# Four networks in one kernel: another order ahead of the loop, and the last batch in two halves

## Chip, core and metric

The kernel runs on one core of a Trainium2 chip. The metric is the device time of one execution in microseconds (us).

## What is computed

Four layers with a residual sum after each, on x of 8 batches of 128 rows and 512 columns. Layers 0, 1 and 3 are a product with a 512x512 weight plus a low-rank adapter that the batch chooses; layer 2 is attention with 32 query heads, 8 key heads, rotary positions and a key and value cache of 512 rows read by page.

```
x = x + L0(x)     # base + 2 * gated low-rank, top 2 of 8 by router
x = x + L1(x)     # base + 0.5 * low-rank
q, k = rope(rmsnorm(x Wq)), rope(rmsnorm(x Wk));  v = x Wv
scores = q [cache_k, k]^T * scale, masked past the batch's length
x = x + softmax(scores) [cache_v, v] Wo
x = x + x W3 + b3 + 2 * (x A3) B3
```

## The kernel before

All engines have an order written out by hand; semaphores join them. Every fp32 product is three matmuls (`matmul3`, lines 78 to 80) of high and low parts in fp32r; ACT makes the high part by a copy, DVE or POOL the low part by a subtraction. So each tensor that PE multiplies is split first: x, the keys (`kT`), the queries (`qT`), the new keys (`knT`), the values, the probabilities, the weights.

The program has three parts. **Ahead of the loop** (`beginning` on each engine), layers 0 and 1 run batch by batch in `slot(k)`; then the first attention step starts while batch 7 is still in layer 1. **The loop** takes 64 steps (8 key heads x 8 batches); `over_steps` runs step 1 to 3 and the last ones unrolled. One step has scores, softmax, product with v and the product with Wo, and the projections of the next step beside them. **The ending** does layer 3: `last_times_w`, `last_times_b` on PE, `last_add` on DVE, a store of each batch on SP.

What matters around the change:
- *Weight pieces.* The next head's weights come in pieces of 128x640 through one buffer, Wraw: `load_piece` on SP (line 364), `w_high_part` on ACT (826), `split_piece` on POOL (162); each load waits for the split of the piece before it. Pieces 0 to 7 of head 0 come earlier (`load_first_piece`), piece 8 is `NPIECE`, piece 9 is `AHEAD`.
- *Gathers.* POOL gathers a chunk of the cache by page into a buffer (`gather_chunk`, 570), SP stores it re-ordered in DRAM (`store_chunk`, 386), from where `load_kT` (400) and `load_v` (409) read a step's keys and values. From chunk 8 on there is one buffer, so a gather waits for the store of the one before it. The chunk of step n + 10 (`LEAD`) is gathered in step n.
- *Keys of the step.* `k_rope_mults` and `q_rope_mults` (DVE, 1069), `k_rope_sums` and `q_rope_sums` (POOL, 578 and 579), `norms` (POOL, 595 and 598), `k_norm` (DVE, 1090), `kn_transpose` (PE, 1478), `knT` (ACT 815, DVE 1105). `kv` (ACT, 797 and 798) copies v and squares k, `q_squares` (789) squares q. The tables for the rotary products are made on POOL (703).
- *Softmax.* `mask_max` (DVE, 1114), `negative_max` (1123), `exp` (ACT, 831), `inverse` (DVE, 1129), `normalise` (POOL, 603), `p_transpose` (PE, 1508). Scores have one bank, so a score waits for the `mask_max` of the one before it.
- *x1 and yT.* `high_x1` (ACT, 963) and `low_x1` (DVE, 1332) split the input of layer 1, `high_yT` (978) and `low_yT` (1345) split the input of attention, which SP stores (`store_x`, 441) and loads again (`load_x`, 372).

## Time and profile before

| | |
|---|---|
| median of 3 runs | 1226.5 us (1225.52 to 1227.15) |
| the profiled execution | 1227.87 us, its span 1226.2 us |
| PE busy | 1206.2 us (98%) |
| PE weight load | 1053.3 us (86%) |
| DVE, ACT, POOL busy | 892.2 (73%), 749.4 (61%), 730.1 us (60%) |
| HBM | read 143.39 MB, written 43.00 MB |

Busy shares are means over the whole span. Where an engine waits, and for whom, is in its timeline; the engine that ends a wait is written behind it in brackets. Times in the rows are counted from the span's start. SPq and POOLq are the queues' own instructions, which issue transfers.

### The profile page before, as it was taken

To read this page: it belongs to the slowest core of one execution; us is meant where nothing else is said; L and a number is where in the kernel's file an instruction comes from. 1 tells how busy PE (TensorE), PEld (TensorE's weight loads), DVE (VectorE), ACT (ScalarE), POOL (GpSimd) and SP (SyncE) were. 2 spreads that over 40 slices of the span, in tenths; PEclk is the share of its full clock that TensorE was granted. 3 is DMA by queue.
4 is the path that set the end of the run, shared out by engine and by line. 5 is a ranking of instruction groups with operands and counts; after the bars stand their busy time and mean duration, and the time that the engine had idled before them with its cause. 6 is when DMAs were issued, how large, how long until landed. Compare 5 with 4: busy or idle time off the path is not lost.

```text
span 1226.2 us, 28250 instructions
## 1 busy us (share of the span) xinstructions
PE 1206.2 (98%) x7132; PEld 1053.3 (86%) x7132; DVE 892.2 (73%) x2228; ACT 749.4 (61%) x2012; POOL 730.1 (60%) x901
## 2 busy tenths in 40 slices
PE   8997999999999999999999999999999999999998
PEld 6876888888888888888888888888888888888887
DVE  5654877777777777777777777777777777777753
ACT  3524666666676666676666676666676666676631
POOL 4784656656666656666666666666666666663521
PEclk9999999999999999999999999999999999999999
DMA  6677755445554445554455454445555555553101
GB/s 209 227 283 237 212 166 144 139 150 167 153 165 140 143 149 167 152 167 137 143 153 167 152 163 139 146 152 166 153 157 143 142 156 162 157 154 74 40 17 52
DMA packets 235709, 186.77 MB, mean 152 GB/s; under 512 B 142362, under 2 KB 185122, under 8 KB 235682
## 3 DMA queue, kind: packets, MB, share of 16 engines
q1 hardware_dynamic: 225026, 148.68, 42.3%
q0 software_dynamic: 10080, 36.70, 8.7%
q10 hardware_dynamic: 576, 1.05, 0.2%
q8 instruction: 14, 0.23, 0.1%
q14 instruction: 13, 0.11, 0.0%
HBM read 143.39 MB, written 43.00 MB: 152 GB/s over the span
## 4 chain that ended last, share of the span: by engine, by line
PE 89%; POOL 3%; DMA 2%; SPq 2%; DVE 1%; issue 1%; ACT 0%; ACTq 0%; POOLq 0%; DVEq 0%
PE SP L78 12%; PE SP L79 12%; PE SP L80 12%; PE PP L1508 11%; PE MB L78 7%; PE MB L80 7%; PE MB L79 7%; PE MA L78 6%; PE MA L80 6%; PE MA L79 6%; PE SP L1470 2%; DMA chunk<-in_kv_chunks,chunk_rows 1%; POOL WL L162 1%; PE MB L1478 1%; DMA Wraw<-in_W 0%
## 5 line engine op out<-in xcount | busy, mean ns | idle before, releaser
L842 ACT ACTIVATE PH<-PP 128x512 fp32r<-128x512 f32 x320 | 190.3, 596 | 239.7 <-PE MA L80 173.8
L603 POOL TENSOR_SCALAR S<-S,rinv 128x640 f32<-128x640 f32 x256 | 204.5, 799 | 199.0 <-DVE rinv L1129 198.2
L1114 DVE CUSTOM_DVE_ANT_0 S<-SP,mask 128x640 f32<-128x640 f32 x256 | 209.7, 819 | 74.2 <-PE SP L80 66.4
L1133 DVE TENSOR_TENSOR PL<-PP,PH 128x512 fp32r<-128x512 f32 x320 | 218.8, 684 | 41.0 <-ACT PH L842 40.9
L831 ACT ACTIVATE S<-S,nbias,rstd 128x640 f32<-128x640 f32 x256 | 234.7, 917 | 9.5 <-DVE nbias L1123 9.4
L1508 PEld LDWEIGHTS PP<-ident,S 128*128 128x128 f32 x1280 | 155.7, 141 | 35.2 <-DVE PL L1133 0.8
L1508 PE MATMUL PP<-ident,S 128*128 128x128 f32 x1280 | 181.3, 272 | 0.6 <-DVE PL L1133 0.6
L78 PE MATMUL SP<-KTP,QTP 128*128 128x320 f32 x512 | 169.9, 332 | 1.0 <-DVE QTP L1100 0.6
L79 PE MATMUL SP<-KTP,QTP 128*128 128x320 f32 x512 | 158.4, 309 | 0.0
L80 PE MATMUL SP<-KTP,QTP 128*128 128x320 f32 x512 | 158.0, 309 | 0.0
L78 PE MATMUL MA<-PH,VH 128*128 128x512 f32 x320 | 141.7, 443 | 0.4 <-DVE PL L1133 0.3
L578 POOL TENSOR_TENSOR roped<-rt 128x64 f32<-128x64 f32 (+1 forms) x128 | 68.0, 531 | 121.9 <-DVE rt L1069 121.8
L80 PE MATMUL MA<-PH,VL 128*128 128x512 f32 x320 | 126.2, 394 | 0.0
L79 PE MATMUL MA<-PL,VH 128*128 128x512 f32 x320 | 126.0, 394 | 0.0
L570 POOL DMA_INDIRECT chunk<-in_kv_chunks,rows x56 | 84.1, 1503 | 56.0 <-POOL rows L564 56.0
L78 PE MATMUL SP<-WH,X 128*128 (+1 forms) x272 | 113.1, 416 | 0.0
L79 PE MATMUL SP<-WL,X 128*128 (+1 forms) x272 | 107.9, 397 | 0.0
L80 PE MATMUL SP<-WH,X 128*128 (+1 forms) x272 | 107.6, 396 | 0.0
L162 POOL TENSOR_TENSOR WL<-Wraw,WH 128x640 f32 (+1 forms) x63 | 99.0, 1571 | 14.4 <-ACT WH L826 7.8
L78 PEld LDWEIGHTS SP<-KTP,QTP 128*128 128x128 f32 x512 | 96.8, 189 | 8.9 <-DVE mx L1114 1.8
L79 PEld LDWEIGHTS SP<-KTP,QTP 128*128 128x128 f32 x512 | 97.0, 189 | 5.7
L80 PE MATMUL MB<-WH,OL 128*128 (+1 forms) x256 | 101.4, 396 | 0.0
(212 smaller groups left out, 2924.6 us busy)
## 6 DMA issues: line engine op xcount, KB each, us to landing
X<-x_parts SPq DMA_DIRECT2D x64, 512.0 KB, 4.2
Wraw<-in_W SPq DMA_DIRECT2D x63, 320.0 KB, 3.3
kT_pages<-chunk SPq DMA_DIRECT2D x66, 256.0 KB, 2.5
v_pages<-chunk SPq DMA_DIRECT2D x66, 256.0 KB, 2.8
KR<-kT_pages SPq DMA_DIRECT2D x64, 256.0 KB, 5.3
VR<-v_pages SPq DMA_DIRECT2D x64, 256.0 KB, 2.9
mask<-mask_rows SPq DMA_DIRECT2D x64, 128.0 KB, 3.2
x_parts<-KTP SPq DMA_DIRECT2D x12, 256.0 KB, 3.0
```

Of the source, the lines that this page charges most:

```text
L78: pe.matmul(out, lhs[0], rhs[0], start=start, stop=False)
L79: pe.matmul(out, lhs[0], rhs[1], start=False, stop=False)
L80: return pe.matmul(out, lhs[1], rhs[0], start=False, stop=stop)
L162: return nc.gpsimd.tensor_tensor(lo, src, f32(hi), ALU.subtract)
L570: pool.indirect_dma_start(bounce[at], None, v["kv_chunks"], bass.IndirectOffsetOnAxis(ap=column, axis=0))\
L578: pool.tensor_tensor(o[:, :, 0:H], a[:, :, 0:H], b[:, :, H:D], ALU.subtract)
L603: pool.tensor_scalar(S[:, j.half, h, :], S[:, j.half, h, :], rinv[:, j.half, h:h + 1], 1.0, ALU.mult, ALU.mult).then_inc(probs, 1)
L831: act.activation(s, s, ACT.Exp, bias=nbias[:, j.half, h:h + 1], scale=rstd[:, j.half, h:h + 1], accum_out=rsum[:, j.half, h:h + 1]).then_i ...
L842: act.activation(P_parts(t)[0], pT_banks[t % 2], ACT.Copy).then_inc(p_high, 1)
L1114: dve.tensor_tensor_reduce(out=halves(S[:, j.half, h, :]), in0=halves(score_bank)[:, :, 0:NK // 2], in1=halves(mask[:, j.half, :]), scale=1.0,
L1133: dve.tensor_tensor(P_parts(t)[1], pT_banks[t % 2], f32(P_parts(t)[0]), ALU.subtract).then_inc(p_split, 1)
L1508: last = pe.transpose(pT_banks[t % 2][:, h * T:(h + 1) * T], S[:, j.half, h, t * P:(t + 1) * P], ident[:, :])
```

## The change

Ahead of the loop the order is changed on four engines (PE's is not). On SP, piece 8 is loaded right behind the first keys, then mask 0, v 0, the second keys; piece 9 comes ahead of `load_x` 2 and the store of chunk 9; the store of chunk 10 comes after the last `store_x`. On POOL, piece 8 is split ahead of gather 9, and gather 10 comes after step 1's norms. On ACT, `kv` of step 0 moves from slot 6 to slot 7 behind `high_x1`, `kT` comes after `qT`, `knT` after the high part of piece 8, and the high part of piece 9 ahead of `exp` 1. On DVE, the key products of step 0 move to slot 7, `k_norm` ahead of the second sum, `kT` after `qT`; the second step's `kT` comes later.

In the ending, batch 7's product, sum and store are made in two halves of 256 columns, the second in the other bank.

```
@@ sync @@
-                    if k == 5:
-                        sp.wait_ge(first_split, NPIECE - ON_DVE)
-                        load_piece(NPIECE)
...
                         load_kT(Step(0, 0))
-                        load_kT(Step(0, 1))
-                        load_v(Step(0, 0))
+                        sp.wait_ge(first_split, NPIECE - ON_DVE)
+                        load_piece(NPIECE)
                         sp.wait_ge(mask_stored, 16)
                         load_mask(Step(0, 0))
+                        load_v(Step(0, 0))
+                        load_kT(Step(0, 1))
                         load_mask(Step(0, 1))
                         store_chunk(Step(0, NCH))
+                sp.wait_ge(w_split, 1)
+                load_piece(AHEAD)
                 load_x(Step(0, 2))
                 store_chunk(Step(0, NCH + 1))
-                sp.wait_ge(w_split, 1)
-                load_piece(AHEAD)
-                store_chunk(Step(0, LEAD))
                 store_x(B - 2)
...
                 store_x(B - 1)
+                store_chunk(Step(0, LEAD))
                 load_mask(Step(0, 2))
...
-            for k in range(B):
+            for k in range(B - 1):
                 sp.wait_ge(last_done, k + 1)
                 sp.dma_start(v["out"][k, :, :], row(k)).then_inc(stored, 16)
-            sp.wait_ge(stored, 16 * B)
+            for h in range(2):
+                sp.wait_ge(last_done, B + h)
+                some = slice(h * DM // 2, (h + 1) * DM // 2)
+                sp.dma_start(v["out"][B - 1, :, some], row(B - 1)[:, some]).then_inc(stored, 16)
+            sp.wait_ge(stored, 16 * (B + 1))
@@ gpsimd, beginning @@
                 norms(Step(0, 0))
+                split_piece(NPIECE, 1)
                 gather_chunk(Step(0, NCH + 1))
-                split_piece(NPIECE, 1)
-                gather_chunk(Step(0, LEAD))
                 split_piece(AHEAD, 2)
                 k_rope_sums(Step(0, 1))
                 q_rope_sums(Step(0, 1))
                 norms(Step(0, 1))
+                gather_chunk(Step(0, LEAD))
@@ scalar, slot @@
                 if k == 7:
+                    kv(Step(0, 0))
                     q_squares(Step(0, 0))
...
-                elif k == 7:
-                    kT(Step(0, 0))
...
-                if k == 6:
-                    kv(Step(0, 0))
                 if k == 7:
                     qT(Step(0, 0))
-                    knT(Step(0, 0))
+                    kT(Step(0, 0))
                     act.wait_ge(base_done, B)
                     w_high_part(NPIECE, 1)
+                    knT(Step(0, 0))
@@ scalar, beginning @@
                 high_low(B - 1)
+                w_high_part(AHEAD, 2)
                 exp(first, 1)
...
                 high_yT(B - 2)
-                w_high_part(AHEAD, 2)
                 kv(second)
@@ vector, last_add @@
-                dve.tensor_tensor(row(k), last_banks[k % 2], row(k), ALU.add).then_inc(last_done, 1)
+                if k < B - 1:
+                    dve.tensor_tensor(row(k), last_banks[k % 2], row(k), ALU.add).then_inc(last_done, 1)
+                    return
+                for h in range(2):
+                    some = slice(h * DM // 2, (h + 1) * DM // 2)
+                    dve.wait_ge(last_base, B + h)
+                    dve.tensor_tensor(row(k)[:, some], last_banks[(k + h) % 2][:, some], row(k)[:, some], ALU.add)\
+                        .then_inc(last_done, 1)
@@ vector, slot_step @@
                 if k == 7:
+                    dve.wait_ge(tabs_done, 8)
+                    k_rope_mults(Step(0, 0))
                     q_rope_mults(Step(0, 0))
...
+                add(k)
                 if k == 7:
-                    kT(Step(0, 0))
-                add(k)
+                    k_norm(Step(0, 0))
                 if k > 0:
                     add1(k - 1)
...
-                if k == 6:
-                    dve.wait_ge(tabs_done, 8)
-                    k_rope_mults(Step(0, 0))
                 if k == 7:
                     qT(Step(0, 0))
-                    k_norm(Step(0, 0))
+                    kT(Step(0, 0))
                     knT(Step(0, 0))
@@ vector, beginning @@
-                kT(second)
                 low_yT(B - 2)
...
                 inverse(first, 1)
+                kT(second)
@@ tensor @@
+            def last_half(h):
+                k = B - 1
+                pe.wait_ge(last_done, k - 1 + h)
+                pe.wait_ge(last_xT_split, k + 1)
+                some = slice(h * DM // 2, (h + 1) * DM // 2)
+                for c in range(KC):
+                    at = W_BASE3 + c * DM + h * DM // 2
+                    matmul3(pe, last_banks[(k + h) % 2][:, some], [t[:, c * T:(c + 1) * T] for t in last_x(k)],
+                            (WH[:, at:at + DM // 2], WL[:, at:at + DM // 2]), c == 0, False)
+                pe.wait_ge(last_low_split, k + 1)
+                matmul3(pe, last_banks[(k + h) % 2][:, some], low_parts(k), [t[:, some] for t in last_B], False, True)\
+                    .then_inc(last_base, 1)
...
+                    if k == B - 1:
+                        last_half(0)
+                        last_half(1)
+                        break
                     last_times_w(k)
                     last_times_b(k)
```

How the order stands on two engines at the place that the text speaks of. First SP, the transfers from `load_x` of step 1 on. KR is a step's keys, VR its values, Wraw a weight piece, x_parts the stored input of attention, kT_pages and v_pages the stored chunk. Before:

```order
L372 DMA X<-x_parts 128x1024
L400 DMA KR<-kT_pages 128x16x32 x2
L409 DMA VR<-v_pages 128x4x128
L378 DMA mask<-mask_rows 128x512 x2
L386 DMA kT_pages<-chunk 128x512
L386 DMA v_pages<-chunk 128x512
L364 DMA Wraw<-in_W 128x640
L441 DMA x_parts<-KTP 128x512 x2
L372 DMA X<-x_parts 128x1024
```

With the change:

```order
L400 DMA KR<-kT_pages 128x16x32
L364 DMA Wraw<-in_W 128x640
L378 DMA mask<-mask_rows 128x512
L409 DMA VR<-v_pages 128x4x128
L400 DMA KR<-kT_pages 128x16x32
L378 DMA mask<-mask_rows 128x512
L386 DMA kT_pages<-chunk 128x512
L386 DMA v_pages<-chunk 128x512
L441 DMA x_parts<-KTP 128x512 x2
L364 DMA Wraw<-in_W 128x640
L372 DMA X<-x_parts 128x1024
```

The first weight piece stands behind one key load instead of behind eight transfers, and the second one ahead of the load of X.

Then ACT, from step 0's keys to `kv` of step 1 (KTP holds split keys, QTP split queries or x1, WH high weights, S scores). Before:

```order
L807 ACTIVATE KTP<-KR 128x512
L811 ACTIVATE QTP<-SP 128x512
L815 ACTIVATE KTP<-MB 128x128
L826 ACTIVATE WH<-Wraw 128x640
L963 ACTIVATE QTP<-PP 128x512
L831 ACTIVATE S,rsum<-S,nbias,rstd 128x640
L970 ACTIVATE OH<-PP,select 128x128
L831 ACTIVATE S,rsum<-S,nbias,rstd 128x640
L807 ACTIVATE KTP<-KR 128x512
L978 ACTIVATE VH<-PP 128x512
L826 ACTIVATE WH<-Wraw 128x640
```

With the change:

```order
L814 ACTIVATE QTP<-SP 128x512
L810 ACTIVATE KTP<-KR 128x512
L829 ACTIVATE WH<-Wraw 128x640
L818 ACTIVATE KTP<-MB 128x128
L966 ACTIVATE QTP<-PP 128x512
L834 ACTIVATE S,rsum<-S,nbias,rstd 128x640
L973 ACTIVATE OH<-PP,select 128x128
L829 ACTIVATE WH<-Wraw 128x640
L834 ACTIVATE S,rsum<-S,nbias,rstd 128x640
L810 ACTIVATE KTP<-KR 128x512
L981 ACTIVATE VH<-PP 128x512
```

Both weight pieces have moved up: the first ahead of the new keys' split, the second ahead of the second exponential.

## Rows read from the trace of the kernel before

**Rows 1.** The page, part 4: the chain that ended last, by engine
```profile
PE 89%; POOL 3%; DMA 2%; SPq 2%; DVE 1%; issue 1%; ACT 0%; ACTq 0%; POOLq 0%; DVEq 0%
```
**Rows 2.** Windows: length, busy us of each engine (instructions), clock, DMA share, GB/s
```profile
core 0: us, PE busy (x) PEld busy (x) DVE busy (x) ACT busy (x) POOL busy (x), PEclk, DMA share, GB/s
...
100.00:104.00 4.00, 2.10 (x14) 1.58 (x14) 2.60 (x6) 0.36 (x2) 0.00 (x0) 1.00 0.87 263
...
108.00:112.00 4.00, 4.00 (x20) 3.96 (x21) 0.90 (x4) 1.38 (x3) 0.26 (x1) 0.58 0.45 173
...
126.43:1160.00 1033.57, 1032.83 (x6174) 908.23 (x6172) 792.07 (x1982) 679.72 (x1856) 634.21 (x793) 1.00 0.51 149
```
**Rows 3.** PE's timeline: start, us, operation, [us idle before <- what ended it]
```profile
92.42 0.33 PE L78 MATMUL PP<-QTP,PH 128*128 128x128 f32 x1 [2.14 <-DVE QTP L1332]
...
102.37 0.33 PE L1478 MATMUL MB<-ident,knew 128*128 128x128 f32 x1 [1.90 <-DVE knew L1090]
...
107.90 0.33 PE L78 MATMUL PP<-QTP,PH 128*128 128x128 f32 x1 [3.10 <-DVE QTP L1332]
...
126.43 1.03 PE L1508 MATMUL PP<-ident,S 128*128 128x128 f32 x8
```
**Rows 4.** SP's timeline of issues, 91 to 112 us
```profile
91.03 4.30 SPq L400 DMA_DIRECT2D KR<-kT_pages  x2
...
100.25 0.47 SPq L364 DMA_DIRECT2D Wraw<-in_W  x1
...
110.25 0.33 SPq L386 DMA_DIRECT2D kT_pages<-chunk  x1
...
111.10 0.46 SPq L364 DMA_DIRECT2D Wraw<-in_W  x1
```
**Rows 5.** ACT's timeline, 90 to 113 us
```profile
90.45 0.28 ACT L797 ACTIVATE VR<-MB 128x128 f32<-128x128 f32 x1 [5.89 <-DVE rt L1069]
...
98.96 0.63 ACT L807 ACTIVATE KTP<-KR 128x512 fp32r<-128x512 f32 x1 [3.49 <-DMA KR<-kT_pages]
...
105.90 0.74 ACT L826 ACTIVATE WH<-Wraw 128x640 fp32r<-128x640 f32 x1 [2.89 <-DMA Wraw<-in_W]
...
112.90 0.92 ACT L831 ACTIVATE S<-S,nbias,rstd 128x640 f32<-128x640 f32 x1 [2.40 <-DVE nbias L1123]
```
**Rows 6.** DVE's timeline, 99 to 119 us
```profile
99.63 0.69 DVE L1095 TENSOR_TENSOR KTP<-KR,KTP 128x512 fp32r<-128x512 f32 x1 [3.43 <-ACT KTP L807]
...
111.84 0.82 DVE L1114 CUSTOM_DVE_ANT_0 S<-SP,mask 128x640 f32<-128x640 f32 x1 [2.98 <-PE SP L80]
...
118.13 1.27 DVE L1069 TENSOR_TENSOR rt<-SP,tabs 128x512 f32<-128x512 f32 x2
```
**Rows 7.** POOL's timeline, 91 to 126 us
```profile
91.48 1.55 POOL L162 TENSOR_TENSOR WL<-Wraw,WH 128x640 fp32r<-128x640 f32 x1
...
95.46 1.21 POOL L598 TENSOR_TENSOR rstd<-var,neg_half 128x5 f32<-128x5 f32 x1
105.33 1.06 POOL L570 DMA_INDIRECT chunk<-in_kv_chunks,chunk_rows  x1 [8.66 <-DMA v_pages<-chunk]
...
113.58 0.96 POOL L570 DMA_INDIRECT chunk<-in_kv_chunks,chunk_rows  x1 [5.32 <-DMA v_pages<-chunk]
...
122.58 3.12 POOL L603 TENSOR_SCALAR S<-S,rinv 128x640 f32<-128x640 f32 x4
...
125.87 1.10 POOL L570 DMA_INDIRECT chunk<-in_kv_chunks,chunk_rows  x1 [0.17 <-issue]
```
**Rows 8.** DMA view of 95 to 105 us, then of 105 to 115 us: KB, us to landing
```profile
Wraw<-in_W SPq DMA_DIRECT2D x1, 320.0 KB, 5.6
...
Wraw<-in_W SPq DMA_DIRECT2D x1, 320.0 KB, 4.7
```
**Rows 9.** The end: two widths of matmul, the last add, the stores' landing
```profile
1214.46 0.28 PE L79 MATMUL SP<-WL,WH 128*128 128x256 f32 x1
...
1222.42 0.40 PE L80 MATMUL SP<-WH,QTP 128*128 128x512 f32 x1
1222.92 0.69 DVE L1212 TENSOR_TENSOR resid<-SP,resid 128x512 f32<-128x512 f32 x1 [2.75 <-PE SP L80]
...
DMA to landing us min/median/max: 2.0/2.0/2.3
```

## The prediction

> **What bounds the kernel now.** I read the page's chain first: 89% of the time to the end is PE's own work [rows 1]. The table of windows says where the rest lies. From 126.43 to 1160 us PE is busy 1032.83 of 1033.57 us [rows 2], so the loop has nothing to win and nothing in which a delay could be absorbed: whatever moves PE's first transpose of probabilities (126.43, the last of [rows 3]), moves the end by the same amount. Nothing that the change touches is in the loop. So there are two places: the stretch from 90 to 126 us, and the last 4 us.
>
> In PE's timeline of the first stretch the reader is to see three waits, 2.14, 1.90 and 3.10 us long, before 92.42, 102.37 and 107.90 [rows 3]; the granted clock of 108 to 112 us is 0.58 of full, so most of that window ran at 1.2 instead of 2.4 GHz [rows 2]. Each wait leads to a queue in another engine:
> - Before 92.42: ACT stands 5.89 us for batch 0's key products on DVE [rows 5], which wait for the tables; the split of the rotated x1 stands behind them.
> - Before 102.37: PE wants knew (k_norm). DVE stood 3.43 us in the split of step 0's keys until 99.63 [rows 6], ACT 3.49 us for their load [rows 5], and k_norm is behind that split, although rstd has been ready since 95.46 + 1.21 = 96.67 [rows 7].
> - Before 107.90: ACT waited for weight piece 8 until 105.90 [rows 5]. SP issued it at 100.25 [rows 4], behind two key loads (4.30 us of issue) and everything after them; it took 5.6 us to land [rows 8].
>
> Piece 9 is issued only at 111.10 [rows 4], since SP stood at gather 9's store until 110.25, and POOL's gather 9 itself had stood 8.66 us [rows 7].
>
> **The change, part by part.** Times are on the old run's axis.
>
> *Key products after the split of x1 (k_rope_mults, kv).* PE's transposes for x1 of batch 6 end near 87.5; with nothing ahead of their splits PE has them long before q_project ends at 90.1. PE's next product starts at 90.1 instead of 92.42: 2.3 us earlier. The added cost is that q_squares wait for products which cannot start before the tables, as now; q's products follow at once, so statistics come about 1.9 us earlier. POOL still splits piece 7 until 91.48 + 1.55 = 93.03 [rows 7] and then works as now, so rstd stays at 96.67.
>
> *k_norm ahead of the key split.* It now runs at 96.7, PE's kn_transpose at 98.0 rather than 102.37 (2.3 us from the first item, 1.9 from this). The next wait takes over: the scores need the keys, whose load keeps its place and lands at 98.9 [rows 5]; both splits end at 100.3. So the first scores start at 100.3 instead of 102.9, a gain of 2.6.
>
> *Piece 8 right behind the first key load.* SP issues it when POOL has split piece 7, 93.1, seven us earlier. It sits behind the keys in the same queue, so it lands after 98.9; 320 KB at the 263 GB/s of 100 to 104 us [rows 2] are 1.2 us: 100.1. Its bounds are 98.9 and, with the 5.6 us of [rows 8] counted from there, 104.5. The nearest row is the rate, so 100.1. In ACT knT now stands behind this piece: 100.1 + 0.74 + 0.3, then 0.3 on DVE: the second half of score 0 starts at 101.5, about 1.2 us of waiting inside it. The first product with low x1 (107.90 now) starts at 102.7: 5.2 us earlier. SP's other moved issues (mask 0, v 0, second key load, mask 1, store of chunk 8, store of x1) all come before they are wanted; the second key load is not read before 108.
>
> *Piece 9 ahead of load_x and two stores, its ACT part ahead of exp 1.* SP now waits for nothing but POOL's split of piece 8 (102.4) and issues at 102.5. Landings of a piece took 4.7 to 5.6 us [rows 8]; I take 4.7, since less is queued than at 100.25: 107.2, and keep 106.3 to 108.5. This is the new critical load: exp 1, the second keys, the split of yT and, through DVE's order, the mask of score 2 now stand behind it. From its landing: ACT 0.74 (piece), 0.92 (exp), 0.63, 0.63 [rows 5]; DVE 0.69 (yT), some 0.4 (key products, from the 128x512 pair of [rows 6]), 0.82 (mask), 0.2; together 4.9 us after small overlaps, so q's products start at 112.1. From there to POOL's first normalise the old run took 118.13 to 122.58 = 4.45 us [rows 6, 7]: 116.6.
>
> *Gather 10 ahead of normalise.* It adds 1.1 us and 0.15 of start on POOL exactly there (a gather is 1.06 to 1.1 us, [rows 7]), then four normalises 3.12: 121.0. PE by itself would be at its transpose near 119.7, so the gather costs the 1.3 us. PE starts at 121.0 instead of 126.43: **5.4 us earlier**. The cover is thin: gather 10 starts 2.8 us later than now (113.58), its store follows near 122, and gather 11, which in the old order started at 125.87 without a wait for data, now waits on it until about 124.5 with POOL's rotary sums behind it. POOL has some 3.6 us of waits to give in step 1, so I charge 0.3, bounds 0 and 1.5.
>
> *The clock.* If PE's wait is not long enough to lower it, 1.5 us of stretched matmuls (108.6 to 112) go; that is inside the 5.4. Before the fall PE stood 1.90 and 3.10 us within 8 us; now 1.8 and 0.6 us in the like stretch, then about 1.3 before score 3.
>
> *Last batch in halves.* PE streams as many columns. A matmul half as wide takes 0.28 instead of 0.40 us [rows 9]; they overlap, so 15 more cost 0, at most 15 x 0.08 = 1.2 us. The first half's add and store lie beside the second half's product. The second half's add is shorter: 0.69 [rows 9] becomes 0.4 (bounds 0.35 and 0.69). The last store moves 128 KB instead of 256 KB; that took 2.0 us [rows 9], and I take 0.1 off (bounds 0 and 1.0). Sum: 0.4 earlier. The Trainium skill, "DMA: Bandwidth & Descriptors", section "Anatomy of one DMA", says that about 2.0 us of every transfer is fixed and not bound to its size; by that rule the smaller store would return next to nothing, and this part would be 0.3.
>
> **Sum.** 5.4 - 0.3 + 0.4 = 5.5 us. The profiled execution took 1227.87 us (span 1226.2 and 1.6 around it): 1222.4. It stands 1.4 us above the median of the three runs, 1226.5; against the median the forecast is **1221.0 us**.
>
> **Rivals.**
> 1. *The clock falls all the same* in the first waits: +1.5 us on the forecast, 1222.5. For: waits stay in PE, 1.8 us in one piece. Against: they are half as long. Chance 0.14.
> 2. *The pieces stay late.* Moving a load in SP does not make the 16 engines faster; they were 0.87 busy from 100 to 104 us [rows 2]. If piece 9 lands at 109.8 to 110.5, PE's transpose comes at 123.6 to 124.3: 2 to 3 us gained, 1224.0. Chance 0.13.
> 3. *Gather 11 stalls POOL* long enough for step 1's k_norm and PE behind it: the 0.3 becomes 2, 1222.7. Chance 0.06.
> 4. *Slower: piece 9 lands where it lands now, 115.8, with exp 1 behind it.* By the chain above PE's transpose comes 13.8 us after that landing, so the new order loses from a landing at 112.6 on; at 115.8 the transpose is at 129.6, 3.2 us late, with 0.4 back at the end: 1229.3. For: the load hangs on POOL's split of piece 8, and this on the first piece's landing. Against: SP no longer stands at gather 9's store before it, and piece 8 would have to land 6 us later than I say. Chance 0.04.
> 5. *No change*: piece 8 lands as late as now and uses up what the key norm gives, or the halves cost their upper bound: within 2 us of 1226.5. Chance 0.03.
>
> **How the numbers follow.** The forecast has 0.60. Its own range is 1219.3 to 1223: piece 9 between 106.3 and 108.5 and the other bounds. With rivals 1 to 3, 1219.0 to 1224.3 holds 8 in 10. Against 1226.5, 0.2% (about what a measurement of this kernel can tell from no change) is 2.5 us: faster by more means below 1224.0. That is the forecast, rivals 1 and 3 and somewhat over half of rival 2: 0.86. Within: 0.09. Slower by more: 0.05.
>
> **What would show it.** Right: PE without a wait near 90 to 92; knew before 97.5; both scores' halves started by 101.7; piece 9 landed by 108; a wait of 1 to 2 us before score 3; PE's first transpose of probabilities at 120 to 122 with POOL's last normalise ending just ahead of it; loop steps of the old length; last add about 0.4 us. Wrong: first transpose later than 124, or PE waits in steps 1 to 3 that the old trace does not have, or matmuls of the last batch that do not keep their pace.

## The result and the profile after

The changed kernel takes 1223.48 us (median of 9 runs, 1222.11 to 1225.07) where the kernel before takes 1226.83 (9 runs, 1224.96 to 1229.05). The medians are 3.35 us apart; the ratio is 0.9975, 95% interval [0.9966, 0.9983], which is about 3.1 us (2.1 to 4.2). The kernel is faster, by more than the 0.2% (2.5 us) that the prediction names, though the interval reaches a little below that. The time is 2.5 us above the predicted 1221.0: outside the forecast's own range (1219.3 to 1223), and inside the wider one that takes in rivals 1 to 3 (1219.0 to 1224.3). The profiled execution took 1224.26 us with a span of 1222.4 (before: 1227.87 and 1226.2): 3.6 us less, where the sum said 5.5.

The diff moved the line numbers; in the rows below p_transpose is L1515, kn_transpose L1485, the gather L573, the normalise L606, k_norm L1091, the mask's maximum L1115, the high part of a weight piece L829.

PE's timeline of the profile after: start, us, operation, and in brackets the idle time before it and what ended it. It answers to [rows 3].

```profile
98.13 0.28 PE L1485 MATMUL MB<-ident,knew 128*128 128x128 f32 x1
...
99.58 0.38 PE L78 MATMUL SP<-KTP,QTP 128*128 128x320 f32 x1 [0.74 <-issue]
...
101.58 0.22 PE L78 MATMUL PP<-QTP,PH 128*128 128x128 f32 x1
...
111.66 0.63 PE L78 MATMUL SP<-KTP,QTP 128*128 128x320 f32 x1 [2.87 <-DVE mx L1115]
...
121.29 0.39 PE L80 MATMUL SP<-WH,X 128*128 128x512 f32 x1
121.52 1.04 PE L1515 MATMUL PP<-ident,S 128*128 128x128 f32 x8
...
133.71 0.33 PE L1485 MATMUL MB<-ident,knew 128*128 128x128 f32 x1 [0.91 <-DVE knew L1091]
...
150.63 0.27 PE L1485 MATMUL MB<-ident,knew 128*128 128x128 f32 x1
```

The last two transposes of keys, as they stood before:

```profile
137.36 0.27 PE L1478 MATMUL MB<-ident,knew 128*128 128x128 f32 x1
...
154.12 0.27 PE L1478 MATMUL MB<-ident,knew 128*128 128x128 f32 x1
```

The waits of 2.14 and 1.90 us are gone, and the first product with low x1 starts at 101.58 instead of 107.90. A single wait of 2.87 us stands now before score 3, so of the 7.14 us of waits of [rows 3], 3.61 us are left in two pieces. The first transpose of probabilities is 4.91 us earlier (121.52 for 126.43). The wait at 133.71 is new: in step 1 of the loop, PE waits 0.91 us for the key norm of step 2's keys. That row is 3.65 us earlier than before, the next one 3.49, and it stays at 3.5 through the loop. So 1.4 of the 4.9 us are given back in step 1 of the loop.

The two weight pieces, in SP's timeline of issues and then in ACT's, which answer to [rows 4] and [rows 5]:

```profile
93.11 1.82 SPq L364 DMA_DIRECT2D Wraw<-in_W  x1
...
101.92 0.63 SPq L364 DMA_DIRECT2D Wraw<-in_W  x1
...
111.12 0.34 SPq L386 DMA_DIRECT2D kT_pages<-chunk  x1
...
122.39 0.34 SPq L386 DMA_DIRECT2D kT_pages<-chunk  x1
```

```profile
98.13 0.63 ACT L810 ACTIVATE KTP<-KR 128x512 fp32r<-128x512 f32 x1 [0.59 <-DMA KR<-kT_pages]
99.06 0.74 ACT L829 ACTIVATE WH<-Wraw 128x640 fp32r<-128x640 f32 x1 [0.31 <-DMA Wraw<-in_W]
...
107.10 0.74 ACT L829 ACTIVATE WH<-Wraw 128x640 fp32r<-128x640 f32 x1 [3.47 <-DMA Wraw<-in_W]
```

Piece 8 is in ACT at 99.06 instead of 105.90, within a microsecond of the keys that go ahead of it in the queue. Piece 9 is issued at 101.92 and used from 107.10. The two rows of kT_pages are the stores of the chunks of gathers 9 and 10: each gather can go out only when the store of the chunk before has been read out of the buffer, which the next view shows.

POOL's timeline of the profile after, answering to [rows 7]:

```profile
105.68 1.07 POOL L573 DMA_INDIRECT chunk<-in_kv_chunks,chunk_rows  x1 [4.24 <-DMA v_pages<-chunk]
...
115.49 1.21 POOL L601 TENSOR_TENSOR rstd<-var,neg_half 128x5 f32<-128x5 f32 x1
116.90 1.06 POOL L573 DMA_INDIRECT chunk<-in_kv_chunks,chunk_rows  x1 [0.20 <-issue]
118.02 3.14 POOL L606 TENSOR_SCALAR S<-S,rinv 128x640 f32<-128x640 f32 x4
126.65 1.02 POOL L573 DMA_INDIRECT chunk<-in_kv_chunks,chunk_rows  x1 [5.49 <-DMA v_pages<-chunk]
```

Gather 10 starts at 116.90 instead of 113.58, its chunk is stored from 122.39, and gather 11 then holds POOL for 5.49 us (no wait for data before). The rotary sums, the statistics and k_norm for step 2's keys are behind it, and that is where the 0.91 us on PE come from.

The table of windows, with the same columns as [rows 2]:

```profile
108.00:112.00 4.00, 1.13 (x5) 0.65 (x4) 2.19 (x7) 2.45 (x8) 2.08 (x3) 0.86 0.30 114
112.00:116.00 4.00, 4.00 (x13) 3.41 (x13) 2.81 (x9) 3.00 (x12) 2.68 (x4) 0.50 0.99 318
116.00:120.00 4.00, 4.00 (x20) 3.29 (x19) 1.80 (x5) 0.88 (x2) 3.75 (x5) 0.79 1.15 272
```

PE is busy 1.13 of 4 us from 108 to 112, and the granted clock then stands at 0.50 (1.2 GHz) from 112 to 116. Finer windows have it there from 110.9, within the wait before score 3, to 117.7: 6.8 us, where it was low for 3.4 us (108.6 to 112) before. The slow stretch has moved behind score 3 and grown.

The end, in PE's and DVE's timelines and in the view of the output's transfers, answering to [rows 9]:

```profile
1219.16 0.28 PE L80 MATMUL SP<-WH,QTP 128*128 128x256 f32 x1
```

```profile
1217.79 0.42 DVE L1219 TENSOR_TENSOR resid<-SP,resid 128x256 f32<-128x256 f32 x1 [1.12 <-PE SP L80]
1219.47 0.42 DVE L1219 TENSOR_TENSOR resid<-SP,resid 128x256 f32<-128x256 f32 x1 [1.26 <-PE SP L80]
```

```profile
DMA to landing us min/median/max: 1.7/2.0/2.0
```

The first half's add ends at 1218.21, before PE's last product; the last add takes 0.42 us and the shortest landing is 1.7 us instead of 2.0.

### The profile page after: what moved, and what is told of

Read it like the earlier page. It is cut to its first block, busy times and chain, and to the rows that moved or that the text cites. A ratio compares the mean times of both kernels' runs of the same rounds, so it can differ in the third digit from the quotient of the medians.

```text
span 1222.4 us, 28283 instructions
## 1 busy us (share of the span) xinstructions
PE 1207.7 (99%) x7147; PEld 1056.4 (86%) x7147; DVE 893.4 (73%) x2229; ACT 750.2 (61%) x2012; POOL 730.4 (60%) x901
## 4 chain that ended last, share of the span: by engine, by line
PE 89%; POOL 5%; DMA 2%; issue 2%; SPq 2%; DVE 1%; ACT 0%; ACTq 0%; POOLq 0%
PE SP L78 12%; PE SP L79 12%; PE SP L80 12%; PE PP L1515 11%; PE MB L78 7%; PE MB L80 7%; PE MB L79 7%; PE MA L78 6%; PE MA L80 6%; PE MA L79 6%; PE SP L1477 2%; POOL WL L162 1%; POOL tabs L706 1%; PE MB L1485 1%; DMA Wraw<-in_W 0%
## 5 line engine op out<-in xcount | busy, mean ns | idle before, releaser
L606 POOL TENSOR_SCALAR S<-S,rinv 128x640 f32<-128x640 f32 x256 | 205.0, 801 | 198.2 <-DVE rinv L1130 197.5
L1115 DVE CUSTOM_DVE_ANT_0 S<-SP,mask 128x640 f32<-128x640 f32 x256 | 209.9, 820 | 73.4 <-PE SP L80 65.6
L1515 PEld LDWEIGHTS PP<-ident,S 128*128 128x128 f32 x1280 | 155.7, 141 | 35.1 <-DVE PL L1134 0.8
L1515 PE MATMUL PP<-ident,S 128*128 128x128 f32 x1280 | 181.2, 272 | 0.6 <-DVE PL L1134 0.6
L573 POOL DMA_INDIRECT chunk<-in_kv_chunks,rows x56 | 84.0, 1499 | 56.0 <-POOL rows L567 56.0
L78 PEld LDWEIGHTS SP<-KTP,QTP 128*128 128x128 f32 x512 | 96.7, 189 | 12.9 <-DVE mx L1115 4.7
```

The costliest lines, as they stand in the source:

```text
L78: pe.matmul(out, lhs[0], rhs[0], start=start, stop=False)
L573: pool.indirect_dma_start(bounce[at], None, v["kv_chunks"], bass.IndirectOffsetOnAxis(ap=column, axis=0))\
L606: pool.tensor_scalar(S[:, j.half, h, :], S[:, j.half, h, :], rinv[:, j.half, h:h + 1], 1.0, ALU.mult, ALU.mult).then_inc(probs, 1)
L1115: dve.tensor_tensor_reduce(out=halves(S[:, j.half, h, :]), in0=halves(score_bank)[:, :, 0:NK // 2], in1=halves(mask[:, j.half, :]), scale=1.0,
L1515: last = pe.transpose(pT_banks[t % 2][:, h * T:(h + 1) * T], S[:, j.half, h, t * P:(t + 1) * P], ident[:, :])
```

## The experiments

The theory at the start was the prediction's own, with the size of one term open: **A**, each removed wait is worth what stood behind it, the clock's fall costs little, and what was lost against the forecast is the stall at gather 11. Its rivals: the clock is what is missing; piece 9's part ahead of exp 1 is; or single parts do it all. Each kernel was timed in five rounds beside the kernel before, whose medians in the four sessions were 1226.81, 1226.77, 1225.84 and 1226.44 us; so compare the ratios, not the medians of different sessions (first session: the four rows from a_again to warm_gap; second: the four from keys_only to reorder; third: piece_gather, store8_early and loads_again; fourth: piece_gather2).

| kernel | median us | ratio, 95% interval |
|---|---|---|
| a_again | 1224.24 | 0.9979 [0.9970, 0.9988] |
| w9_late | 1223.97 | 0.9977 [0.9968, 0.9986] |
| g10_early | 1223.63 | 0.9973 [0.9963, 0.9982] |
| warm_gap | 1225.05 | 0.9985 [0.9976, 0.9994] |
| keys_only | 1226.70 | 0.9997 [0.9988, 1.0006] |
| loads_only | 1225.27 | 0.9989 [0.9981, 0.9998] |
| halves_only | 1227.00 | 0.9999 [0.9990, 1.0007] |
| reorder | 1222.95 | 0.9967 [0.9954, 0.9980] |
| piece_gather | 1222.29 | 0.9965 [0.9952, 0.9979] |
| store8_early | 1223.42 | 0.9976 [0.9966, 0.9987] |
| loads_again | 1224.95 | 0.9992 [0.9983, 1.0001] |
| piece_gather2 | 1222.85 | 0.9973 [0.9962, 0.9984] |

**a_again**, the changed kernel unedited.

> The changed kernel itself, beside the others on the same chip. Expected: 3.0 to 4.0 us below the kernel before; PE's first transpose of probabilities at 121.3 to 121.8 us, gather 11 issued at about 126.6 us, PE about 1 us idle before kn_transpose in step 1, the granted clock low for 3 to 7 us after the wait before score 3.

1224.24 us, 0.9979, which is 2.6 us below the kernel before and not 3.0 to 4.0. Two measurements of the same kernel differ by 0.0004 here, and by 0.0008 for piece_gather below; less than that tells nothing. The trace has nearly the same waits up to score 3, but the clock is low for 3.4 us only (111.2 to 114.6):

```profile
111.83 0.64 PE L78 MATMUL SP<-KTP,QTP 128*128 128x320 f32 x1 [2.79 <-DVE mx L1115]
...
114.45 0.50 PE L80 MATMUL MA<-WH,QTP 128*128 128x512 f32 x1
114.78 0.40 PE L78 MATMUL MA<-WH,QTP 128*128 128x512 f32 x1
...
121.98 1.09 PE L1515 MATMUL PP<-ident,S 128*128 128x128 f32 x8 [1.60 <-POOL S L606]
```

A 128x512 matmul takes 0.63 us ahead of 114.45 and 0.40 after it. PE arrives 1.60 us before POOL's last normalise here, while in the profile after it came with the slow clock just behind it. So the fall of the clock and POOL's chain run beside each other: undoing the fall uncovers POOL. The transpose is no earlier for it (121.98), since the four normalises took 3.75 us, 3.14 in the profile after. Gather 11 starts at 126.08, PE waits 0.50 us before the kn_transpose in step 1 of the loop, and the loop runs 4.01 us earlier than before.

**w9_late**: ACT takes piece 9 behind the split of yT again, so exp 1 does not wait for it.

```
                 high_low(B - 1)
-                w_high_part(AHEAD, 2)
                 exp(first, 1)
...
                 high_yT(B - 2)
+                w_high_part(AHEAD, 2)
                 kv(second)
```

> The changed kernel, with ACT's high part of piece 9 back behind the split of yT (its old place). Theory A (piece 9's place in ACT makes PE's 2.87 us wait before score 3): exp 1 starts at about 105.0 instead of 107.7, the wait of 2.87 us falls below 0.5, the clock stays high, PE's first transpose of probabilities comes at 118.3 to 119.5 instead of 121.5; gather 11 then waits longer behind chunk 10's store and takes 0.5 to 1.5 us of it back, so 1 to 2.5 us below the changed kernel in the end. Theory B (the order in ACT doesn't matter, since POOL's gather 10 and normalise end the chain): the wait goes but the transpose stays within 0.5 us of 121.5, and the total within 0.3 us.

The wait before score 3 fell to 0.95 us (A said below 0.5) and the clock stayed up there; the transpose came at 120.23, earlier than B had it and later than A. The median of 1223.97 is no lower than a_again's 1224.24, so A's 1 to 2.5 us did not come. The profiled run (1227.48 us) is the slowest of eleven, so its trace shows the mechanism and not the median. PE's timeline:

```profile
110.07 0.41 PE L78 MATMUL SP<-KTP,QTP 128*128 128x320 f32 x1 [0.95 <-DVE mx L1115]
...
120.23 1.09 PE L1515 MATMUL PP<-ident,S 128*128 128x128 f32 x8 [1.62 <-POOL S L606]
...
131.80 0.66 PE L1477 MATMUL SP<-ident,roped 128*128 128x128 f32 x4 [2.02 <-POOL roped L582]
...
134.26 0.48 PE L1485 MATMUL MB<-ident,knew 128*128 128x128 f32 x1 [1.12 <-DVE knew L1091]
```

The transpose of probabilities is 1.3 us earlier than in the changed kernel, but gather 11 does not move with it. Gather 10 went out 1.6 us earlier (115.32), took 8.1 us to land where it took 5.5 in the profile after, and gather 11 stands at 127.23 with 7.05 us of waiting before it. So POOL's sums come late and PE waits 3.14 us in step 1 of the loop. Then the clock falls inside the loop, which its table of windows shows:

```profile
132.00:136.00 4.00, 2.88 (x12) 2.13 (x11) 2.43 (x6) 0.87 (x2) 3.60 (x5) 0.68 0.75 270
136.00:140.00 4.00, 4.00 (x13) 3.42 (x12) 0.87 (x2) 1.74 (x3) 1.89 (x2) 0.50 0.65 158
```

What was won before the loop is lost in step 1: PE's lead over the kernel before goes from 6.6 to 0.3 us, 3.1 us by the waits and the rest, 3.2 us, by the clock, low from 133.3 to 140.2. Eight of the eleven runs had a mean granted clock of 1.000, so no such fall; they took 1224.0 us on average, which is still no better than a_again. The rival that piece 9's place ahead of exp 1 is what the forecast missed falls.

**g10_early**: gather 10 ahead of the norms on POOL, its store ahead of the two stores of x on SP.

```
+                gather_chunk(Step(0, LEAD))
                 norms(Step(0, 1))
-                gather_chunk(Step(0, LEAD))
...
+                store_chunk(Step(0, LEAD))
                 store_x(B - 1)
-                store_chunk(Step(0, LEAD))
```

> The changed kernel, with gather 10 ahead of step 1's norms on POOL and the store of chunk 10 ahead of the last store_x on SP. Theory A (gather 11 waits for chunk 10, POOL stands, k_norm of step 1 is late, PE loses 1.1 to 1.4 us there): gather 10 starts at about 114.7 instead of 116.9, gather 11 at 123 to 124.5 instead of 126.65, PE's wait before kn_transpose in step 1 (0.91 us) goes, 0.9 to 1.3 us below the changed kernel. Rival (the missing 1.4 us come from the low clock, which this leaves as it is): within 0.3 us of it.

Gather 10 at 114.12, gather 11 at 123.08 with 2.88 us before it, and no wait before the kn_transpose in step 1 of the loop: the 0.91 us are gone. PE still loses 0.5 us there, in a wait for the mask's maximum. The profiled time is 1222.75 us, 1.5 and 1.0 less than the changed kernel's two profiled ones; the medians differ by 0.6 (0.9973 against 0.9979 on the same chip), inside their intervals. The trace shows the stall at gather 11 as the cause of PE's wait in step 1; that its removal is worth 0.9 to 1.3 us in the time, as theory A has it, is not shown.

**warm_gap**: 48 transposes of the identity into a bank that nothing reads, in PE's wait before score 3. They add work that no output depends on.

```
                 times_w1(B - 1, range(KC // 2))
+                pe.wait_ge(low_split, B)
+                for i in range(48):
+                    pe.transpose(h_bank, ident[:, :], ident[:, :])
                 score(first, 3)
```

> The changed kernel, with 48 transposes of the identity on PE in its wait before score 3, so that the clock has no reason to fall; they write a bank that nobody reads until it is written again. Theory A (POOL's last normalise, 121.16, ends just ahead of PE, so the low clock costs next to nothing): clock stays at 1.00 from 108 to 120 us, PE waits instead for POOL, its first transpose of probabilities at 121.2 to 121.4, the total within 0.4 us of the changed kernel. Rival (6.8 us at half the clock are what is missing from the forecast): 1.5 to 3 us below it.

The granted clock is 1.000 in all eleven runs, and the ratio is 0.9985, no better than the changed kernel: the rival's 1.5 to 3 us did not come. PE's timeline, then one row of POOL's:

```profile
109.28 2.89 PE L1830 MATMUL PP<-ident 128*128 128x128 f32 x25
111.80 2.89 PE L1830 MATMUL PP<-ident 128*128 128x128 f32 x25
114.44 0.39 PE L78 MATMUL SP<-KTP,QTP 128*128 128x320 f32 x1
...
121.52 1.06 PE L1515 MATMUL PP<-ident,S 128*128 128x128 f32 x8
...
132.55 0.66 PE L1477 MATMUL SP<-ident,roped 128*128 128x128 f32 x4 [0.88 <-POOL roped L582]
...
135.02 0.33 PE L1485 MATMUL MB<-ident,knew 128*128 128x128 f32 x1 [1.11 <-DVE knew L1091]
```

```profile
118.30 3.13 POOL L606 TENSOR_SCALAR S<-S,rinv 128x640 f32<-128x640 f32 x4
```

The added transposes do not fit in the wait. DVE has the mask's maximum at 112.43, and score 3 starts only at 114.44, some 1.95 us late. That the transpose of probabilities stands at 121.52, to the hundredth where it was with the low clock, is therefore chance, and A's picture of PE waiting there for POOL is not seen. What the trace does give is the price of a fall. From score 3 to the transpose PE takes 7.08 us at the full clock. In a_again, with 3.4 us low, it takes 8.56 us up to its wait for POOL, and in the profile after, with 6.8 us low, 9.86. A fall costs PE 1.5 or 2.8 us there. POOL's last normalise ends at 121.43 here, at 121.94 in a_again and at 121.16 in the profile after; with score 3 on time PE would have been ready near 119.6 (an estimate from these rows) and would have waited for it. So the clock's fall before the loop is not what the forecast lacks: it delayed the transpose by at most the 0.36 us by which PE came behind POOL in the profile after. The losses are again in step 1 of the loop, behind a gather 11 at 127.97.

**keys_only**: the kernel before with only the keys' part of the change on DVE and ACT (key products and squares in slot 7, k_norm ahead of the split of the keys, the keys split after the queries); SP, POOL and the ending as before. DVE's part of the edit:

```
                 if k == 7:
+                    dve.wait_ge(tabs_done, 8)
+                    k_rope_mults(Step(0, 0))
                     q_rope_mults(Step(0, 0))
...
+                add(k)
                 if k == 7:
-                    kT(Step(0, 0))
-                add(k)
+                    k_norm(Step(0, 0))
```

> The kernel before, with only the part on DVE and ACT in slots 6 and 7 (key products after the split of x1, k_norm ahead of the second sum, keys split after the queries); pieces, gathers and halves as before. Theory A (each wait hides behind the next, and the pieces are the last of them): PE's waits of 2.14 and 1.90 us go, kn_transpose comes at 98 instead of 102.4, but the product with low x1 still waits for ACT, which waits for piece 8 until about 105.8, so it stays at 107.9, PE's first transpose of probabilities at 126.4 and the total within 0.5 us of the kernel before. Rival (each part gives its own share): 2 to 2.6 us faster.

0.9997. The waits at 92.42 and 102.37 are gone, and this row of PE's timeline took their place:

```profile
107.23 0.47 PE L78 MATMUL PP<-QTP,PH 128*128 128x128 f32 x1 [5.91 <-DVE QTP L1330]
```

ACT's row for piece 8 stands at 105.23 with 6.38 us of waiting before it, against 105.90 and 2.89 in [rows 5]. The transpose of probabilities is at 125.69, 0.7 us earlier, as the piece is. The clock is low for 10.2 us (103.7 to 113.9) around the longer wait, and even so nothing is lost at the transpose. Four microseconds of removed waits are worth nothing here, since the load behind them comes when it did. Theory A held.

**loads_only** and **loads_again**: the changed kernel with DVE's and ACT's slots 6 and 7 as before, but for ACT's split of the new keys, which stays behind piece 8; so SP, POOL, piece 9 and the halves are changed and the keys' part is not. Parts of the edit:

```
                 if k == 7:
-                    kv(Step(0, 0))
                     q_squares(Step(0, 0))
...
+                if k == 6:
+                    kv(Step(0, 0))
...
+                if k == 7:
+                    kT(Step(0, 0))
                 add(k)
-                if k == 7:
-                    k_norm(Step(0, 0))
```

> The changed kernel, with DVE's and ACT's slots 6 and 7 in the old order (ACT: keys, queries, piece 8, new keys): only loads, gathers, piece 9 and halves are changed. Theory A (piece 9's landing at about 107 sets PE's first transpose of probabilities whatever the keys do): PE keeps the waits of 2.14 and 1.90 us, the wait before score 3 shrinks from 2.9 to about 1, the transpose stays at 121 to 122 and the total is within 0.5 us of the changed kernel. Rival (shares add up): 2 to 2.5 us slower than the changed kernel.

> The kernel loads_only once more, for a second profile and more times, since its first ran from 1222.0 to 1228.4 us while the profiled one was its fastest. Theory A (PE's short waits one behind the other make the clock fall in some executions and not in others, and each fall costs up to half of its length): the times spread over 4 us or more again, and a profiled execution in the middle or above shows a stretch of 3 to 7 us at the lower clock. Rival (the transfers land at other times): the same spread with the clock high throughout, and piece 9 or gather 11 later by 2 us or more.

Two measurements, 0.9989 and 0.9992: 1.0 to 1.3 us below the kernel before, halves included, against 2.6 to 3.1 for the whole change. That is between theory A (as fast as the changed kernel) and the rival (2 to 2.5 us slower). Of the two waits A let stand, that of 1.90 us shrank to 0.22. The two profiled runs are 0.3 us apart at 92 us and 1.8 to 2.1 us apart from 100 us on. PE's timeline of the first and of the second, then one window of the second:

```profile
91.98 0.33 PE L78 MATMUL PP<-QTP,PH 128*128 128x128 f32 x1 [2.10 <-DVE QTP L1342]
...
100.25 0.33 PE L1488 MATMUL MB<-ident,knew 128*128 128x128 f32 x1 [0.22 <-DVE knew L1093]
...
120.58 1.09 PE L1518 MATMUL PP<-ident,S 128*128 128x128 f32 x8 [1.62 <-POOL S L606]
```

```profile
92.27 0.33 PE L78 MATMUL PP<-QTP,PH 128*128 128x128 f32 x1 [2.08 <-DVE QTP L1342]
...
102.07 0.33 PE L1488 MATMUL MB<-ident,knew 128*128 128x128 f32 x1 [0.20 <-DVE knew L1093]
...
122.67 1.09 PE L1518 MATMUL PP<-ident,S 128*128 128x128 f32 x8 [1.63 <-POOL S L606]
```

```profile
96.00:100.00 4.00, 4.00 (x16) 3.11 (x16) 0.83 (x3) 0.63 (x1) 1.08 (x1) 0.78 1.13 298
```

In the second the clock fell once, for 3.4 us, after the wait at 92; in the first it did not. SP's key load is also 1.6 us later there (91.44 for 89.84), and ACT has the keys at 98.56 instead of 96.84, so how much of the 2.1 us is the clock's stays open. The spread of the second measurement was 2.9 us, less than the 4 expected. The first trace is of the fastest run of this kernel, 1222.03 us where the median is 1225: in it the transpose is at 120.58, 0.9 us earlier than in the changed kernel, so with the clock high the part of the keys was not needed. By the mean granted clock of single runs, three of the first twelve were at 1.000 and took 1223.7 us on average, three at 0.996 or 0.997 and took 1227.5. By the ratios the part of the keys, worth nothing alone, is worth 1.3 to 2.1 us once the loads have moved; with intervals of 1 us on each side, that the two need each other is likely, and not shown. The traces suggest how it would come: the keys' part takes away the wait of 2.1 us after which the clock can fall.

**halves_only**: the kernel before with only the last batch in halves. PE's part of the edit:

```
+                    if k == B - 1:
+                        last_half(0)
+                        last_half(1)
+                        break
                     last_times_w(k)
```

> The kernel before, with only the last batch in two halves. Theory A: add 0.42 us instead of 0.69, landing 1.7 instead of 2.0, PE's last product as long as before within 0.1 us: 0.4 to 0.6 us less from PE's last 512-wide product to the last landing, and a median 0 to 1 us lower, which the runs can hardly tell from none. Rival (15 more matmuls cost their 0.08 us each): 0.6 us longer or more.

0.9999 [0.9990, 1.0007]. In the trace the last matmul starts at 1222.49 and the last store has landed at 1224.97, 2.48 us, against 3.23 (1222.42 to 1225.65) before: 0.7 us, of which the shorter add is 0.27 and the landing 0.3. But the half-width products end later than full ones would: batch 6's last product starts 0.17 us earlier than in the kernel before, the last landing is 0.68 earlier, so the halves give 0.5 us. It is below what five rounds tell. Ahead of the loop this is the kernel before, and in its trace the clock is low for 6.8 us (108.4 to 115.2) instead of 3.4, with the transpose of probabilities at 126.25 and not later: there too the longer fall cost nothing.

**reorder**: w9_late, and gather 9's and 10's chain drawn together: store 8 ahead of the second key load, gather 10 ahead of the rotary sums, store 10 ahead of the last store_x. SP's and POOL's main parts of the edit:

```
-                        load_kT(Step(0, 1))
-                        load_mask(Step(0, 1))
                         store_chunk(Step(0, NCH))
+                load_kT(Step(0, 1))
+                load_mask(Step(0, 1))
...
                 split_piece(AHEAD, 2)
+                gather_chunk(Step(0, LEAD))
                 k_rope_sums(Step(0, 1))
```

> The changed kernel with four further moves: ACT's high part of piece 9 back in its old place, the store of chunk 8 ahead of the second key load and mask 1 on SP, gather 10 between the split of piece 9 and step 1's rotary sums on POOL, the store of chunk 10 ahead of the last store_x. Theory A (piece 9 in ACT's order, then the chain of gather, store, gather is what holds POOL): gather 9 at 101 to 103, gather 10 at 108.5 to 111, gather 11 without a wait of over 3 us, no gather ahead of normalise, PE's first transpose of probabilities at 117 to 118.5 and the same step 1 as before: 7 to 9 us below the kernel before. Rival (the transfers are bound by the 16 engines, so that the order only moves the queue): the transpose no earlier than 120, at most 6 us below the kernel before.

0.9967. Gather 9 went out at 101.47, but its store only at 108.64, and gather 10 at 113.56 now stood ahead of the sums: PE waited 4.46 us for them before the transpose of roped (116.54), and its first transpose of probabilities came at 122.69, 1.2 us later than in the changed kernel. The clock was low for 6.8 us from the end of that wait on. Gather 11 at 121.52 then had only 0.31 us to wait. The stall changed its place. The rival held, with at most 6 us and a transpose not before 120. The profiled run (1224.94 us) is the slowest of five, so the trace does not say why the ratio is lower than the changed kernel's.

**piece_gather**: w9_late and g10_early together.

> The changed kernel with both moves that each helped its own wait: ACT's high part of piece 9 in its old place, and gather 10 ahead of step 1's norms with the store of chunk 10 ahead of the last store_x. Theory A (the two waits are one behind the other, piece 9's first, gather 11's after it): PE's first transpose of probabilities at 119 to 120.5, gather 11 at 121 to 123.5, no wait over 1 us in step 1, and 5.5 to 7.5 us below the kernel before, that is 2 to 4 below the changed kernel. Rival (the gathers' chain through the 16 engines is the bound, so that a faster ahead only waits longer there): 3 to 4.5 us below the kernel before, with PE idle for over 1 us in step 1.

0.9965 [0.9952, 0.9979]. The wait before score 3 is 0.87 us, p_transpose starts at 120.59, gather 11 at 123.05, and no wait in step 1 of the loop is over 1 us. In their place PE waits ahead of the loop for the norm of step 1's keys, which comes behind gather 10:

```profile
117.04 0.33 PE L1485 MATMUL MB<-ident,knew 128*128 128x128 f32 x1 [2.29 <-DVE knew L1091]
```

The clock falls at 118.8 behind that wait, for 3.7 us. A's picture of step 1 came, its 5.5 to 7.5 us did not: the ratio says 4.3 us, the rival's size without the rival's wait.

**store8_early**: piece_gather with store 8 ahead of the second key load and mask, as in reorder.

> The kernel piece_gather, with the store of chunk 8 ahead of the second key load and mask 1 on SP. Theory A: gather 9 at about 102 instead of 105, chunk 9 stored 1 to 3 us earlier, gather 10 no longer waits for it; 0 to 1 us below piece_gather. Rival (gather 9 then shares the engines with the second keys and stores and takes as much longer, as in reorder, where it took 7 us): within 0.4 us of piece_gather, or slower since piece 9 lands later.

0.9976. Gather 9 at 102.08 instead of 105.23, gather 10 at 114.13, no earlier than 113.58: the chunk of gather 9 was stored at 111.09, 9.0 us after the gather, against 5.3 us (105.23 to 110.53) in piece_gather. So a gather among the loads took longer (7.2 us in reorder), and piece 9, issued behind it, came to ACT at 109.01 instead of 107.46. The rival held: the kernel is 1.3 us slower than piece_gather by the ratios.

**piece_gather2**, the same kernel once more.

> The same kernel as piece_gather, once more, beside its own runs of the kernel before. Theory A (it is the better order: no wait over 1 us in step 1, and PE at its first transpose of probabilities about 1 us earlier than in the changed kernel): ratio 0.9960 to 0.9972 again, 1.0 us or more under the changed kernel's 0.9975 and 0.9979. Rival (the five runs of the first time lay low by chance, and the order wins nothing that lasts): ratio 0.9972 to 0.9980, no different from the changed kernel.

0.9973 [0.9962, 0.9984]. The trace repeats (waits 0.62 and 2.39, p_transpose at 120.80, gather 11 at 122.78), the ratio does not: the mean of the two is 0.9969, which the changed kernel's 0.9975 and 0.9979 can't be told from. The spans of the profiled runs are 1221.4 and 1220.6 us against the changed kernel's 1222.4 and 1221.9; the rival's range holds, and that it is the better version is not shown.

## Why the prediction came out as it did

- **What bounds the kernel**: held. What p_transpose gains before the loop is found again at the end, less what step 1 gives back: 3.49 us from step 2 on, 3.51 at batch 6's last product, 4.02 at the last landing.
- **Key products behind the split of x1; k_norm ahead of the key split**: held. No wait at 90, knew at 96.77 (predicted 96.7). First scores at 99.58 (100.3), since the key split ran at 98.13 and 98.79.
- **Piece 8**: in ACT at 99.06, predicted 100.1 from the rate of a busy window. The lower bound, the keys' landing, was nearer. The first product with low x1 came at 101.58 instead of 102.7.
- **Piece 9**: issued 101.92 and in ACT at 107.10, predicted 102.5 and 107.2. From there to q's products 4.6 us, 4.9 predicted.
- **The wait before score 3**: 2.87 us for 1.3. PE arrived 1.1 us earlier than predicted, piece 8 being earlier, and waits for the same piece 9; this moved no end, but it made the assumption on the clock wrong: this step failed. The clock fell (rival 1's mechanism) and stretched PE's work by 2.8 us. Rival 1's price of 1.5 us at the end did not come, since the four normalises started at 118.02 and ended at 121.16 and PE was 0.36 us behind them: all but that hides beside POOL's chain.
- **Gather 10 ahead of normalise**: 1.06 + 0.20, priced at 1.3; normalise at 118.02 for 117.9, its end at 121.16 for 121.0, PE's transpose at 121.52 for 121.0, the last 0.36 us by the clock.
- **Gather 11**: this term failed in its size. Charged 0.3 (bounds 0 and 1.5), it cost 1.25: PE's lead goes from 4.74 us at the transpose of roped in step 1 of the loop (136.24 before, 131.50 now) to 3.49 behind its key norm. In a_again it cost 0.86 (4.87 to 4.01). Another 0.17 went before it, in a wait for the mask's maximum at 122.94. The chunk's store was issued at 122.39, as predicted ("near 122"), but gather 10 took 5.5 us to land (4.0 before) and the v part of the store, issued at 122.77, 3.6 us (2.5 before), so gather 11 started at 126.65, not near 124.5. The value was taken too near its good end; rival 3 was the mechanism, with a size of 2, and had 0.06.
- **The halves**: 0.5 us for 0.4, in the changed kernel as in halves_only. The landing gave 0.3 instead of 0.1, and the half-width products cost 0.1 instead of nothing. The Trainium skill, "DMA: Bandwidth & Descriptors", section "Anatomy of one DMA", gives about 2.0 us as fixed, for a transfer that GpSimd issues, and adds the bytes at 436 GB/s. The prediction left the second part out; an estimate from it is 0.3 us for 128 KB less, and the trace agrees with that (1.7 for 2.0). The fixed 2.0 is not what these stores of SyncE show, as 1.7 us in all lies under it; here the measurement decides.
- **The range and the signs.** The bounds of piece 9 (1.3 us later) and of gather 11 (1.2 us more) alone reach 1223.5, so the upper end of 1223 was too low by the forecast's own terms. The signs of being right came, but for the wait before score 3 (2.87, not 1 to 2). One sign of being wrong came too: the 0.91 us of waiting in step 1.

The account of the profiled runs, 3.6 us for 5.5: 0.5 at p_transpose, 1.1 at gather 11, 0.4 between the last landing (4.02 earlier) and the measured time (3.6), less 0.1 that the ending gave more. The 0.4 is time after the last landing and around the span, and nothing here explains it. Against the medians the step from the profiled run (1224.26) to the median (1223.48) is 0.8 us, for the 1.4 assumed; that, and the 1.9 us of the account, are the 2.5 us. So the result lies in the wide range with the forecast's mechanism and with two of its terms off, gather 11 and the clock.

What stays open: why kernels with waits of different lengths before and in step 1 have medians within 2 us of each other. The traces show the clock falling at different places in them (at 94, 111, 114, 117 to 119 or 133 us) or not at all (warm_gap, the first trace of loads_only), and loads_only shows runs of one kernel 6 us apart. The mean granted clock of single runs gives a part of the answer. In the changed kernel's twenty runs the six at 1.000 took 1223.4 us on average and the six at 0.997 took 1224.5, so even without a fall the time is 2.4 us above the forecast. In loads_only and w9_late runs with a low clock are 3 to 4 us slower than those at 1.000. In the kernel before there is no such order: 23 runs at 0.996 took 1227.2, 36 at 0.997 took 1226.0, 14 at 0.998 took 1227.3. Where the clock falls in each run is not on record.

## What to carry to other kernels

Ahead of a loop that one engine fills, a removed wait can be worth nothing until the next load, gather or semaphore behind it comes earlier too (keys_only); so move the loads first, and follow the chain of buffers (gather, store, next gather) one stage beyond the place that the change speeds up. Price a step that is moved back by when its successor can start, from the full turn of the chain in the trace, not by the slack that its engine seems to have. A single profiled run can lie over 3 us off its median (w9_late 3.5 above, loads_only 3.2 below), as much as the whole gain here, so order experiments by several rounds and use the trace for the mechanism alone. And when a wait is to be filled to test the clock, see that the filling is shorter than the wait: warm_gap's overran it by 2 us.

## What the runs showed of the hardware that was not expected

- A gather's chunk was ready to store 5.3 us after the gather's start when it went out at 105.23, and 9.0 us when it went out at 102.08 among the loads (piece_gather and store8_early).
- The clock fell in a wait of 2.79 us and stayed low for 3.4 us, and in one of 2.87 us in the same kernel for 6.8 us (a 128x512 matmul took 0.63 us in it, 0.40 outside). Around keys_only's wait of 5.91 us it was low for 10.2 us. After a wait of 2.1 us it fell in one run of loads_only's kernel and not in the other.
- A fall costs only what no other engine's chain covers: 2.8 us of stretched matmuls ahead of the loop gave at most 0.36 us at the transpose, while the fall inside w9_late's loop cost 3.2 us.
- SP's issue of a weight piece took 1.82 us right behind a key load (93.11), and 0.63 us at 101.92. In all the traces the two pieces issued behind a key load took 1.4 to 2.5 us and the others 0.3 to 0.8. No run tests the cause.
- Half a store, 128 KB, landed in 1.7 us where 256 KB took 2.0.
